# A two-layer graph network: all whole tiles of source rows gathered by GpSimd

## The diff under test

The lists of tiles that are fetched row by row become empty in both layers. GpSimd then issues an indirect DMA for each of the 830 whole tiles, ScalarE issues no rows, and SyncE issues rows for the short tile alone. Where a line tile split a copy of the logits (layer one) or an add of the sender's rows (layer two) in two or three, it is whole again. With `LINE_TILES1` empty, the loop that mixes rows and loads of `ea` and `ts` has no turns, and each load is issued as soon as its buffer is free.

```diff
-LINE_TILES = [g * TG for g in (21, 29, 37, 53, 61, 77, 85, 101, 109, 117, 133, 141, 157, 165, 181, 189, 197)]
+LINE_TILES = []
 LINE_STEP = 12
-LINE_TILES1 = [g * TG for g in range(LINE_STEP + 7, GROUPS, LINE_STEP)]
+LINE_TILES1 = []
...
-ACT_TILES0 = [SPANS[r][0] * TG + 1 for r in range(ACT_TURNS + 2, TURNS, ACT_TURNS)]
+ACT_TILES0 = []
...
-ACT_TILES = [g * TG for g in range(ACT_STEP + 2, GROUPS, ACT_STEP)]
+ACT_TILES = []
```

## The program it belongs to

```python
h = jnp.maximum(_layernorm(x), 0.0)
# layer one (heads H = 4, C = 32)
t = h @ W + b_lin
sent, recvd = t[src], t[dst]
feat = jnp.concatenate([sent, recvd], axis=1).reshape(-1, H, 2 * C)
logits = leaky_relu(jnp.sum(feat * alpha, axis=-1), 0.2)
e = jnp.exp(logits - segment_max(logits, dst)[dst])
att = e / segment_sum(e, dst, n)[dst]
x = x + segment_sum(att[:, :, None] * sent.reshape(-1, H, C), dst, n).reshape(-1, H * C) + bias
# layer two
h = jnp.maximum(_layernorm(x), 0.0)
ef = (relu(edge_attr @ We1 + be1) @ We2 + be2) * sigmoid(edge_weight[:, None] @ Wt + bt)
msg = relu(jnp.concatenate([h[src], ef], axis=1) @ Wn1 + bn1) @ Wn2 + bn2
x = x + segment_sum(msg, dst, n) + h
```

## Baseline

| what | value |
| --- | --- |
| median of 3 runs | 3306.53 us (3294.1 to 3306.58) |
| the profiled execution | 3319.31 us, span 3317.5 us |
| busy: PE, DVE, ACT, POOL | 54%, 44%, 29%, 47% |
| chain that ended last | SyncE's queue 53%, issue 34%, PE 4% |
| its largest lines | SPq L386 23%, SPq L1237 21%, SPq L108 8% |
| single rows: SyncE, then ScalarE | 2176 and 768 in layer one, 2048 and 1024 in layer two |
| 800 to 1200 us: PE, DVE, ACT, POOL busy | 145.46, 149.74, 94.22, 193.82 us, clock 0.55 |
| 2200 to 2600 us: PE, DVE, ACT, POOL busy | 263.30, 179.52, 107.86, 198.62 us, clock 0.77, 1059 PE matmuls |

### Its profile

How to read it: one execution, slowest core, us unless ns; L and a number is a source line. 1 busy time by engine, 2 the same in 40 slices (tenths; PEclk the granted TensorE clock), 3 DMA queues, 4 the chain that set the end, 5 groups by cost and what they waited for, 6 DMA issues and landing times.

```text
span 3317.5 us, 44334 instructions
## 1 busy us (share of the span) xinstructions
PE 1778.7 (54%) x8834; PEld 1227.6 (37%) x8834; DVE 1463.4 (44%) x5227; ACT 947.5 (29%) x2832; POOL 1556.6 (47%) x1656
## 2 busy tenths in 40 slices
PE   2264443433423534353637667666666666776568
PEld 2243332322322323232534444443443443444345
DVE  2365553343423424354544444444444444444447
ACT  2352231322312313132244222222222222222223
POOL 5535655463634535460154554445444445544441
PEclk6665555555655555555557777777777778777789
DMA  4211211121211111110042323333233233233323
GB/s 119 56 26 44 46 45 39 34 45 28 46 28 33 44 29 42 33 45 8 12 124 62 95 77 91 92 91 85 81 90 84 82 90 92 80 91 92 92 73 104
DMA packets 113031, 213.29 MB, mean 64 GB/s; under 512 B 36224, under 2 KB 76581, under 8 KB 102774
## 3 DMA queue, kind: packets, MB, share of 16 engines
q0 software_dynamic: 51616, 106.59, 13.1%
q1 hardware_dynamic: 54921, 101.96, 10.8%
q10 hardware_dynamic: 6220, 1.91, 0.3%
HBM read 197.43 MB, written 12.88 MB: 63 GB/s over the span
## 4 chain that ended last, share of the span: by engine, by line
SPq 53%; issue 34%; PE 4%; another core or an unknown queue 3%; DVE 3%; ACT 1%; DMA 1%; POOL 0%; ACTq 0%; DVEq 0%; POOLq 0%
SPq L386 23%; SPq L1237 21%; SPq L108 8%; SPq L1233 1%; PE pair L1341 1%; PE pair L1335 1%; PE bank L1350 1%; SPq L1232 1%; PE bank L1361 0%; PE bank L907 0%; DVE acc L1544 0%; PE pair L899 0%; PE bank L1319 0%; DMA ea<-in_ea_t 0%
## 5 line engine op out<-in xcount | busy, mean ns | idle before, releaser
L1284 POOL DMA_INDIRECT acc<-table,index x806 | 766.4, 951 | 814.9 <-DVE pre L1529 507.2
L439 POOL DMA_INDIRECT rows<-table,index x759 | 717.8, 946 | 721.9 <-PE pair L899 361.7
L1335 PE MATMUL pair<-ea,we 64*128 64x512 f32 x416 | 270.9, 736 | 334.8 <-DMA ea<-in_ea_t 322.7
L634 DVE TENSOR_SCALAR onehot<-iota_row,dst_rel 128x128 f32<-128x128 f32 x832 | 240.9, 290 | 472.1 <-remote 354.7
L899 PE MATMUL pair<-onehot,rows 128*128 128x128 f32 x1618 | 389.5, 414 | 0.0
L1544 DVE TENSOR_TENSOR acc<-acc,bank 128x128 f32 x832 | 239.3, 288 | 318.2 <-remote 180.1
L1078 ACT ACTIVATE rows<-rows,edge_w 128x32 f32<-128x32 f32 x1618 | 357.9, 314 | 37.6 <-issue 36.1
L899 PEld LDWEIGHTS pair<-onehot,rows 128*128 128x128 f32 x1618 | 336.1, 306 | 65.7 <-issue 54.0
L639 DVE TENSOR_TENSOR acc<-acc,pair 128x256 f32 x832 | 349.5, 420 | 2.9 <-issue 2.5
L1420 ACT ACTIVATE hidden<-pair,be 128x512 f32<-128x512 f32 x208 | 142.8, 687 | 727.4 <-PE pair L1335 290.6
L1341 PE MATMUL pair<-hidden,we 128*128 128x512 f32 x416 | 290.7, 787 | 97.2 <-ACT hidden L1420 83.2
(11 more groups left out here) (175 smaller groups left out, 1457.0 us busy)
## 6 DMA issues: line engine op xcount, KB each, us to landing
ts<-in_ts SPq DMA_DIRECT2D x52, 1024.0 KB
rows_x<-table SPq DMA_DIRECT2D x2176, 0.5 KB
rows_y<-table SPq DMA_DIRECT2D x2048, 0.5 KB
ea<-in_ea_t SPq DMA_DIRECT2D x52, 512.0 KB
rows_z<-table ACTq DMA_DIRECT2D x1024, 0.5 KB
acc<-table,index POOLq DMA_INDIRECT x806
moments<-table ACTq DMA_DIRECT2D x768, 0.5 KB
rows<-table,index POOLq DMA_INDIRECT x759
```

Of the source, the lines that this page charges most:

```text
L439: gp.indirect_dma_start(rows0[:, n % (RING * TG), :], None, table1, bass.IndirectOffsetOnAxis(index[:, n:n + 1], 0)).then_inc(half_in[g % ...
L1284: gp.indirect_dma_start(rows[:, g % RG1, t, :], None, table, bass.IndirectOffsetOnAxis(index[:, n:n + 1], 0)).then_inc(gathered[g % RG1], 16)
L1335: pe.matmul(bank[g % 2][:, :], we1[:, :], ea[:, g // HALF % 2, edges(g)], start=True, stop=True).then_inc(h1, 1)
```

## Expected

The kernel was taken to wait for the engines that fetch single rows, GpSimd having room for their tiles. 3306.5 us less 340 (layer two) and 234 (layer one) gave 2730 us, range 2590 to 2900.

## Measured

Run time went down by 13.4%.

The kernel after takes 2865.69 us (median of 9 runs, 2848.87 to 2870.7) against 3306.55 us before: a ratio of 0.8659, interval 0.8637 to 0.8681. That is 441 us less, where 576 us less were forecast (2730 us, range 2590 to 2900).

What follows compares the result with a forecast made beforehand.

Steps and rivals of the forecast that it cites:

- GpSimd has room for 47 more gathers: Both layers: GpSimd takes 23 more gathers in layer one and 24 in layer two, some 29 and 30 us.
- The strongest way to the other side: Both layers: back-to-back gathers land late, GpSimd at perhaps 8 us a group, time about 3400 us; chance of slower 0.03.
- Layer two: the wait for the edge features goes, and all of it is won: Layer two: without TensorE's wait for ea a group falls from 7.55 to 5.9 us, 208 x 1.65 = 340 us saved.
- Layer one: the waits ahead of the copy of the logits go: Layer one: ScalarE's row issue and its wait for SyncE's rows go; 26 turns gain 9 us each, 234 us saved.
- A turn falls to GpSimd's 42 us: Layer one: a turn of 32 tiles falls from about 51 us to 42 us, GpSimd's pace with its handshakes.
- The clock may rise: TensorE, no layer named: the clock may rise as TensorE gets denser; no size given.

## Review

### Why the prediction was right, and where its steps missed

The forecast was faster, 2730 us with 2590 to 2900; measured were 2865.69 us, inside the range near its upper end: 441 us less than before where 576 were expected. The main idea held, that GpSimd has room and that the kernel waits for the engines that fetched single rows; the sizes held only in part, and in layer one by luck.

The main cause: SyncE spent 0.69 us on each row that it fetched singly, 2176 rows in 1495.34 us of layer one without a pause and 2048 from 1750 to 3235 us in layer two, so that its queue was full in both layers, and rows (layer one) and the loads of the edge features behind them (layer two) came late. On a second chip, with SyncE's rows alone put back, the kernel took 3147.62 us where it takes 2786.68 with no single rows and 3234.65 with all of them: 361 of 448 us. Layer two then began 86 us after SyncE's last row of layer one, as it had begun 85 us after it in the kernel before. With half of SyncE's rows its queue left the chain of waits, and 122 us came back.

- **GpSimd has room for 47 more gathers.** Right. They add 24 to layer two and 23 to layer one, a gather still takes 946 to 947 ns, and GpSimd waited for free slots of the ring for 225.2 of 1000 us of layer two. The strongest way to the other side, gathers that land late at 8 us a group, did not come: a group of layer two takes 6.2 us.
- **Layer two: the wait for the edge features goes, and all of it is won.** The first half was right, the size was off. The loop (first product at 1777.9 before and 1552.0 us after) fell from some 1518 to 1290 us, 7.30 to 6.20 us a group: 1.10 us less, where 1.65 were forecast (7.55 to 5.9). The 7.55 was read in one stretch of 400 us, and over the whole loop a group took 0.25 us less; the other 0.30 us is the level after. Before, TensorE waited 307.5 us in 1300 for the features, 1.73 us a group; that is gone. But its wait for `hidden`, the first product after ScalarE's relu, grew from 79.6 us in 1300 (0.45 us a group) to 157.2 in 1000 (0.97). Half a microsecond a group came back as another wait, some 110 us over 208 groups; layer two gave 229 us in place of 340. That is most of the 135 us by which the time was missed.
- **Layer one: the waits ahead of the copy of the logits go (ScalarE's issue of its rows, 401.7 us in 1000, and its wait for SyncE's rows, 170.0), and each of 26 turns gains 9 us.** The size was right and the reason only in part. Layer one gave 225 us where 234 were forecast, but the time was in seven turns of 67 to 82 us that waited for late rows of SyncE (192 us); the other full turns took 47 to 55 us before, most of them with 23 us of ScalarE's issue in them, and 45 to 52 us after without it. With ScalarE's rows alone put back, the kernel took 169 us more than without any (2955.33 against 2786.68 us on the second chip), 93 of it in layer one: they are not free. As 361 and 169 us are more than the 448 us of all rows, the two costs overlap; where was not shown.
- **A turn falls to GpSimd's 42 us.** Wrong. Between 165 and 1490 us the forecast counted 26 turns of 51 us; the turns really ran from 189 to 1617 us at a mean of 54.9, and fell to 46.2 us, 47 to 50 in the steady part. The difference (8.7 us) is what was forecast (9) by luck: both levels were too low by some 4 us. GpSimd does not set the pace that was forecast for it: between 300 and 1100 us it still waited 77.4 us for slots.
- **The clock may rise.** It did: the mean granted clock of the loop of layer two went from 0.77 to 0.83, a mixture of 1.2 and 2.4 GHz, while TensorE's recorded busy share of the loop rose from 67% (1020.38 of 1518 us) to 77% (990.42 of 1290 us).

What holds a group at 6.2 us now stays open. With VectorE's address loads left out the kernel took 2781.88 us, and with the first two products of layer two over half of their columns 2778.28 us, where the kernel after takes 2786.68: taking either away gives back nothing. In the second of these runs TensorE's granted clock fell too (0.83 to 0.75), so it does not clear TensorE. What is seen is a pause of several microseconds in most parts of four groups, and the largest share of the chain of the kernel after, 25%, is waits that the profile puts down to no engine. Here is such a pause in the timeline of the kernel after, first TensorE, then ScalarE:

```profile
2105.28 1.12 PE L1335 MATMUL pair<-ea,we 64*128 64x512 f32 x2
...
2109.18 1.12 PE L1335 MATMUL pair<-ea,we 64*128 64x512 f32 x2
2114.26 2.02 PE L1341 MATMUL pair<-hidden,we 128*128 128x512 f32 x2 [3.96 <-ACT hidden L1420]
```

```profile
2105.22 0.63 ACT L1433 ACTIVATE msg<-pre 128x512 f32<-128x512 f32 x1 [2.84 <-issue]
2113.52 0.69 ACT L1420 ACTIVATE hidden<-pair,be 128x512 f32<-128x512 f32 x1 [7.67 <-remote]
```

ScalarE waits until 2113.52 us for a product that the record ends at 2106.40 us (2105.28 + 1.12), and TensorE then waits for ScalarE. In the trace's semaphore events the counts of this product and of the four behind it, which the record ends between 2106.4 and 2110.3 us, all arrive between 2113.50 and 2113.77 us. The ends of TensorE in a profile are modelled. The Trainium skill says as much (Perfetto Trace Analysis, "Summary: the profiler window per engine type"): what is reported for TensorE is an estimated end. This trace agrees, with the 7.1 us between 2106.40 and 2113.52. So the products counted as done later than the record has them, and the pause lies with TensorE or with its counts, and not with ScalarE; no run here shows what TensorE did in that time. VectorE's waits called remote in layer one are of the same kind: in the run without the address loads, VectorE started more than 2 us after the recorded end of the product that it waited for in 47 of 55 waits of over 1 us.

The Trainium skill says (DMA: Bandwidth & Descriptors, "Issuing engines are not separate DMA queues") that DMAs from several engines share the same DMA engines, and that spreading them saves only the time to initiate a DMA, "which is usually small relative to the DMA itself". For rows of 0.5 KB this case differs: the 16 DMA engines were busy 17% of the time in the middle of layer one (800 to 1200 us, before), and the 0.69 us that SyncE spent on a row was what set the pace.

### What to carry to other kernels

When a queue fetches rows one by one, multiply its rows by the time of one issue and set that beside the stage: 17 x 128 x 0.69 us = 1500 us, begun at 98 us and ended at 1593, left nothing over in a layer one of 1678 us, and whatever stands behind the rows in the same queue comes late with them. Read the chain of waits first: it named SyncE's queue for 53%, and that was the main cause, while the turns that held the longest wait in the list (ScalarE's issue, 401.7 us in 1000) and no late row were as long without it. And do not take the whole of a wait that ends as won: of 1.73 us a group, 0.5 came back in the next wait.

### What the runs showed of the hardware that was not expected

Single rows cost more than their queue: half of SyncE's rows, with no wait for a row among the longest, still made the kernel 122 us slower (2908.54 against 2786.68 us), and with ScalarE's rows alone most turns took 52 to 54 us in place of 46 to 48. Rows also cost more to issue where two engines issue them: ScalarE's 32 rows of a turn took 23.54 us in the kernel before, from 664.85 us, and 15.50 us with SyncE's rows left out, from 602.66 us; SyncE's took 0.69 us each, and 0.65 us with ScalarE's left out (the second of each pair on a chip on which the kernel before is 2% faster). What TensorE records as ended can count as done much later: 7.1 us in the pause shown above. The address loads of VectorE, 16 registers for each four groups, gave back nothing when they were left out (2781.88 us). With TensorE's work of layer two cut from 306.69 to 268.22 us in 400 us, the mean granted clock fell from 0.83 to 0.75 and the pace stayed. And the two chips differ by 2% in the kernel before (3306.55 and 3236.91 us).
